# Merging the preparation stages and turning the edge sums around in a two-part graph network kernel

### What is the reference?

```python
deg = jax.ops.segment_sum(ones, dst, num_segments=n_nodes)
dinv = jnp.where(deg > 0, jax.lax.rsqrt(deg), 0.0)
msg = h[src] * (dinv[src] * dinv[dst])[:, None]
out = jax.ops.segment_sum(msg, dst, num_segments=n_nodes) + b   # twice
...
e = relu(_bn(edge_attr @ ee_w1 + ee_b1, ee_g1, ee_bb1)) @ ee_w2 + ee_b2
agg_edge = jax.ops.segment_sum(e, dst, num_segments=N)
h = h + agg_edge
z = h + jax.ops.segment_sum(h[src], dst, num_segments=N)
```

### What does the change do?

- Windows of edge sums have 128 nodes instead of 64: 208 groups instead of 220, 104 in each of the two passes.
- The one-hot is stationary and float32r. The message is split into two float32r parts, the second made by VectorE; both move as 256 columns. Sums land with nodes on partitions. VectorE joins the two halves and GpSimd adds them into `acc_edge`. A new block, `turn_edges`, transposes `acc_edge` before `add_edges`.
- The preparation's blocks up to the degrees become one. The 50 tile counts by node move to ScalarE (sign with a sum). Index rows are gathered inside, half of the centering of attributes is on VectorE, the squares of `x` are on ScalarE. The scaling of nodes goes to ScalarE, a window at a time, with transposes and table stores (in 5 parts) following in the same block.
- Seven parameter rows are loaded in `gcn_nodes` instead of at the start.

```diff
-EWIN = 64
+EWIN = 128
...
-                def count_tiles(table, parts, x, into):
...
-                for w in range(WINDOWS):
-                    count_tiles(last_all, WINDOW, node_id[:, w:w + 1], tile_of[:, w:w + 1])
...
             @block.scalar
             def _(act):
+                act.wait_ge(s_below, 1)
+                for w in range(WINDOWS):
...
+                    nc.scalar.activation(spare_cells[:, at:at + TILES], last_all[0:WINDOW], ACT.Sign, scale=-1.0,
+                                         bias=below[:, w:w + 1], accum_out=signs[:, w:w + 1]).then_inc(s_sign, 1)
...
+                for n in range(RB, len(blocks)):
+                    get_rows(n)
+                    if n - RB < DEGBUFS * DEGWIN:
+                        get_tiles(n - RB)
+                for w in range(len(blocks) - RB, DEGBUFS * DEGWIN):
+                    get_tiles(w)
+                for n in range(EARLY, FCHUNKS, 2):
+                    center_features(n)
                 for w in range(DEGBUFS * DEGWIN, WINDOWS):
                     get_tiles(w)
...
-                onehot = sb(f"onehot{layer}", [P, 2, 2 * GROUP, EWIN], F32, tail)
-                edge_msg = sb(f"edge_msg{layer}", [P, GROUP, 2, DIM], F32, tail)
+                onehot = sb(f"onehot{layer}", [P, 2, 2 * GROUP, EWIN], F32R, tail)
+                edge_msg = sb(f"edge_msg{layer}", [P, GROUP, 2, 2, DIM], F32R, tail)
+                tile_sums = sb(f"tile_sums{layer}", [P, GROUP, DIM], F32, tail)
...
-                                nc.scalar.activation(edge_msg[:].rearrange("p r c d -> p r (c d)"),
-                                                     banks[:, 2:6, 0:2 * DIM], ACT.Relu).then_inc(s_msg, 1)
+                                for h in range(2):
+                                    nc.scalar.activation(message(0, h), products(h), ACT.Relu).then_inc(s_msg, 1)
...
-                    def add_sums(e):
...
+                    def join_sums(e):
                         dve.wait_ge(s_sums, e + 1)
...
+                        if e >= 1:
+                            dve.wait_ge(s_adds, e * GROUP)
+                        v.tensor_copy(tile_sums[:], summed[:, :, 1, :]).then_inc(s_low_sums, 1)
+                        dve.wait_ge(s_low_sums, e + 1)
+                        v.tensor_tensor(tile_sums[:], tile_sums[:], summed[:, :, 0, :], ALU.add).then_inc(s_joined, 1)
+
+                    def low_parts(e):
+                        for h in range(2):
+                            dve.wait_ge(s_msg, 2 * e + h + 1)
+                            v.scalar_tensor_tensor(message(1, h), products(h), 0.0, message(0, h), ALU.max,
+                                                   ALU.subtract).then_inc(s_rest, 1)
...
+                            if 0 <= n - 4 < EDGE_GROUPS:
+                                join_sums(n - 4)
+                            if 0 <= n - 3 < EDGE_GROUPS:
+                                low_parts(n - 3)
                             if 0 <= n - 2 < EDGE_GROUPS:
                                 make_onehot(n - 2)
...
+                                    nc.gpsimd.tensor_tensor(part, part, tile_sums[:, r, :], ALU.add).then_inc(s_adds, 1)
...
                     def sum_messages(e):
-                        pe.wait_ge(s_msg, e + 1)
                         pe.wait_ge(s_hot, e + 1)
-                        if e >= 2:
-                            pe.wait_ge(s_adds, (e - 1) * GROUP)
+                        pe.wait_ge(s_rest, 2 * e + 2)
+                        if e >= 1:
+                            pe.wait_ge(s_joined, e)
                         for r in range(GROUP):
                             for c in range(2):
-                                last = nc.tensor.matmul(bank[6 + e % 2][:, r * EWIN:(r + 1) * EWIN],
-                                                        edge_msg[:, r, c, :], onehot[:, e % 2, 2 * r + c, :],
+                                last = nc.tensor.matmul(summed[:, r], onehot[:, e % 2, 2 * r + c, :], edge_msg[:, r, c],
                                                         start=(c == 0), stop=(c == 1))
...
+        def turn_edges():
...
+                            for q, w in enumerate(ws):
+                                last = nc.tensor.transpose(bank[4 + n % 4][:, q * EWIN:(q + 1) * EWIN],
+                                                           acc_edge[:, w * EWIN:(w + 1) * EWIN], ident[:])
...
-        FIRST_PART = CHUNKS_ALL - 18
+        FIRST_PART = EGROUPS // 2
```

More of the change, by code:

```diff
@@ L160, in program, with rowpar @@
         piece_sums = sb("piece_sums", [P, -(-NODES // WIDE)])
-        def rowpar(name, parts=WINDOW):
+        def rowpar(name, parts):
             return rows[0:parts, ROWS.index(name), :]
@@ L233, in program @@
         node_id = sb("node_id", [WINDOW, WINDOWS], F32, prelude)
+        rows = sb("rows", [P, len(ROWS), DIM], F32, prelude)
         lookup = sb("lookup", [WINDOW, WINDOWS + 1], F32, prelude)
@@ L247, in program @@
[L247 to L251, removed]
+        plan = ExitStack()
@@ new lines, in program @@
+        WB, CB, UB = SLOTS // P, BSLOTS // P, USLOTS // P
+        t_wide = sb("t_wide", [P, WB], F32, plan)
+        t_narrow = sb("t_narrow", [P, CB], F32, plan)
+        t_unit = sb("t_unit", [P, UB], F32, plan)
+        w_unit = sb("w_unit", [P, UB], F32, plan)
+        w_wide = sb("w_wide", [P, WB], F32, plan)
+        w_narrow = sb("w_narrow", [P, CB], F32, plan)
+        ccol = sb("ccol", [P, CB], F32, plan)
+        wcol = sb("wcol", [P, WB], F32, plan)
+        wide_idx = sb("wide_idx", [P, WB], I32, plan)
@@ new lines, in program @@
+        far_row = sb("far_row", [P, 2, P], F32, plan)
+        feat = [sb(f"feat{k}", [WINDOW, FROWS, EDIM], F32, plan) for k in range(FBUFS)]
+        pilot = sb("pilot", [WINDOW, EDIM], F32, plan)
+        block_mask = sb("block_mask", [P, P], F32, plan)
+        fold = sb("fold", [P, EDIM], F32, plan)
+        gram = sb("gram", [P, P], F32, plan)
+        gram_fold = sb("gram_fold", [P, EDIM], F32, plan)
+        cov = sb("cov", [EDIM, EDIM], F32, plan)
+        cov_w = sb("cov_w", [EDIM, DIM], F32, plan)
@@ new lines, in program @@
+        mean_row = sb("mean_row", [1, EDIM], F32, plan)
+        mean_col = sb("mean_col", [EDIM, 2], F32, plan)
+        mean_cols = sb("mean_cols", [EDIM, P], F32, plan)
+        scale_rows = sb("scale_rows", [BIASROW + 1, DIM], F32, plan)
+        shift_rows = sb("shift_rows", [BIASROW + 1, DIM], F32, plan)
+        everywhere = acc2[:].rearrange("p a n -> p (a n)")
+        last_all, wide_all = (everywhere[:, k * TILES:(k + 1) * TILES] for k in range(2))
+        narrow_all, window_all, compared = (everywhere[:, 2 * TILES + k * NTILES:2 * TILES + (k + 1) * NTILES]
+                                            for k in range(3))
@@ new lines, in program @@
+        DEG_AT = 2 * TILES + 3 * NTILES
+        deg_rows = everywhere[0:WINDOW, DEG_AT:DEG_AT + DEGBUFS * DEGWIN * SUPER]\
+            .rearrange("p (b w e) -> p b w e", b=DEGBUFS, e=SUPER)
+        dst_all, dst_next, src_all = (everywhere[0:WINDOW, DEG_AT + k * HROWS:DEG_AT + (k + 1) * HROWS]
+                                      for k in range(3))
+        int_row = everywhere[0:1, DEG_AT:]
+        last_int, end_int = (int_row[:, k * TILES:(k + 1) * TILES].bitcast(I32) for k in range(2))
@@ new lines, in program @@
+        narrow_int = int_row[:, 2 * TILES:2 * TILES + NTILES].bitcast(I32)
+        spare_cells = spare[:].rearrange("p w d -> p (w d)")
+        one_row = spare_cells[0:1]
+        last_dst, end_wide = (one_row[:, k * TILES:(k + 1) * TILES] for k in range(2))
+        end_narrow, tile_iota, last_narrow = (one_row[:, 2 * TILES + k * NTILES:2 * TILES + (k + 1) * NTILES]
+                                              for k in range(3))
+        assert 2 * TILES + 3 * NTILES <= WINDOWS * DIM and DEG_AT + 3 * HROWS <= 2 * COLS
@@ new lines, in program @@
+        JUNKS = WINDOWS * DIM // TILES
+        x_sums, x_rstd = stat[:, 0, :], stat[:, 1, :]
+        PACK = P // EDIM
+        GRAMS = FROWS // PACK
+        SUMS = 4
+        SUMCOLS = FROWS * EDIM // SUMS
+        EARLY = 10
+        PARS = 16 * (4 + len(ROWS) + len(MATS) + 1 + len(COLPARS))
+        attr_by_part = A["edge_attr_16"].rearrange("(p c r) f -> p c r f", p=WINDOW, c=FCHUNKS)
+        s_feat = [sem(f"s_feat{k}") for k in range(FBUFS)]
+        s_cent = [sem(f"s_cent{k}") for k in range(2)]
@@ new lines, in program @@
+        s_const, s_ids, s_par, s_x, s_dst, s_ints, s_rows, s_falls, s_falls_all = sems(
+            "const", "ids", "par", "x", "dst", "ints", "rows", "falls", "falls_all")
+        s_gram, s_gmat, s_gval, s_mask, s_sign, s_below, s_xmean, s_square = sems(
+            "gram", "gmat", "gval", "mask", "sign", "below", "xmean", "xsquare")
+        s_all, s_spread, s_tiles, s_degused, s_shift, s_deg, s_wt, s_wturn, s_wrow, s_back = sems(
+            "all", "spread", "tiles", "degused", "shift", "deg", "wt", "wturn", "wrow", "back")
@@ new lines, in program @@
```

(199 more changed lines are left out.)

417 lines of the change are left out of this document (157 added, 260 removed).

### What did one profiled run look like?

How to read it: one execution, slowest core, us unless ns; L and a number is a source line. 1 busy time by engine, 2 the same in 40 slices (tenths; PEclk the granted TensorE clock), 3 DMA queues, 4 the chain that set the end, 5 groups by cost and what they waited for, 6 DMA issues and landing times. The chain is left out here.

```text
span 3021.4 us, 49343 instructions
## 1 busy us (share of the span) xinstructions
PE 2090.9 (69%) x15249; PEld 1822.6 (60%) x15251; DVE 1507.1 (50%) x4011; ACT 1501.1 (50%) x1737; POOL 172.1 (6%) x98
## 2 busy tenths in 40 slices
PE   3841245555555556999999943999999922499961
PEld 1420133333333336999999943999999912499941
DVE  5974589999999982333333251333333056100001
ACT  0000101234566665666666723666666900599970
POOL 1584100000000000000000000000000010000000
PEclk9975589999999997999999976999999966799985
DMA  3321100011112224222222204222222220443303
GB/s 111 128 82 54 53 7 22 35 46 49 65 71 79 80 84 146 78 78 78 78 78 79 73 3 149 78 78 78 78 78 78 95 69 23 172 157 134 148 1 85
DMA packets 134266, 238.54 MB, mean 79 GB/s; under 512 B 24287, under 2 KB 109894, under 8 KB 127555
## 3 DMA queue, kind: packets, MB, share of 16 engines
q1 hardware_dynamic: 126580, 226.69, 21.5%
q0 software_dynamic: 7504, 9.47, 1.1%
HBM read 179.94 MB, written 56.06 MB: 78 GB/s over the span
## 5 line engine op out<-in xcount | busy, mean ns | idle before, releaser
L1264 PE MATMUL bank<-ring,parts 128*128 128x368 f32 x4998 | 909.3, 337 | 95.1 <-ACT ring L1187 75.3
L1264 PEld LDWEIGHTS bank<-ring,parts 128*128 128x128 f32 x4998 | 838.3, 190 | 124.6 <-issue 98.3
L1012 PE MATMUL bank<-hot_key,hot_low 128*128 128x400 bf16 x1968 | 405.0, 352 | 335.2 <-DVE hot_key L1031 285.4
L1031 DVE TENSOR_SCALAR hot_key<-key_iota,key_steps,worth_steps 128x400 bf16<-128x400 bf16 x1968 | 599.5, 379 | 0.0
L1187 ACT ACTIVATE ring<-raw 128x2208 fp32r<-128x2208 uint8 (+1 forms) x272 | 556.5, 2080 | 12.6 <-DMA raw<-counts 9.5
L1012 PEld LDWEIGHTS bank<-hot_key,hot_low 128*128 128x128 bf16 x1968 | 275.4, 145 | 465.3 <-issue 437.1
L1286 PEld LDWEIGHTS bank<-onehot,edge_msg 128*128 128x128 f32 x3520 | 427.0, 193 | 8.2 <-ACT edge_msg L1176 8.2
L1200 DVE TENSOR_TENSOR onehot<-node_iota,dst_steps 128x512 f32<-128x512 f32 x220 | 152.3, 692 | 555.0 <-PE bank L1286 554.9
L1286 PE MATMUL bank<-onehot,edge_msg 128*128 128x64 f32 x3520 | 421.2, 273 | 7.6 <-ACT edge_msg L1176 7.6
L1176 ACT ACTIVATE edge_msg<-bank 128x1024 f32<-128x1024 f32 x220 | 225.8, 1026 | 369.2 <-PE bank L1274 369.2
L960 ACT ACTIVATE staged<-bank 128x400 uint16<-128x400 f32 x391 | 196.2, 502 | 427.1 <-PE bank L1012 417.5
(11 more groups left out here) (215 smaller groups left out, 1129.3 us busy)
## 6 DMA issues: line engine op xcount, KB each, us to landing
raw<-counts SPq DMA_DIRECT2D x51, 2300.0 KB, 8.4
counts<-staged SPq DMA_DIRECT2D x97, 400.0 KB
attr_ring<-in_attr_tiles SPq DMA_DIRECT2D x880, 16.0 KB, 1.7
feat<-in_edge_attr SPq DMA_DIRECT2D x20, 625.0 KB
table<-nodes SPq DMA_DIRECT2D x3, 3125.0 KB
table_sb<-table SPq DMA_DIRECT2D x18, 384.0 KB, 3.5
nodes<-in_x SPq DMA_DIRECT2D x1, 3125.0 KB
x_rows<-in_x SPq DMA_DIRECT2D x1, 3125.0 KB
```

The source lines that it names most:

```text
L1012: last = nc.tensor.matmul(flat_banks[:, bass.ds(at, BLOCK)], hot_low[:, h, :, k], hot_key[:, h, k, :], start=False, stop=False, skip_group ...
L1031: last = v.tensor_scalar(hot_key[:, h, k, :], key_iota[:], key_steps[:, bass.ds(i * (2 * BATCH) + (h * BATCH + k), 1)], worth_steps[:, bas ...
L1264: last = nc.tensor.matmul(bank[g % 2][:, 0:GCOLS], parts[:, at + s, part, :], ring[:, n % CRING, s, :], start=(k == s == part == 0), stop= ...
```

### What were the times without the change?

| what | us |
|---|---|
| median of 3 runs | 3020.49 |
| profiled execution, its own time / its span | 3023.17 / 3021.4 |
| TensorE matmul / VectorE / ScalarE / GpSimd busy | 2090.9 / 1507.1 / 1501.1 / 172.1 |
| from the start to the end of `edge_w` (L552) | 273.9 |
| index rows (L608 to L679) | 275.1 to 341.3 |
| node scaling, table store, transposes (L791 to L784) | 343.3 to 361, next block's first work at 384.1 |
| count pass's first one-hot (L1027) | 389.4 |
| VectorE busy in 60:120, 120:180, 180:240, 240:300, 300:360 | 56.9, 59.0, 33.2, 30.9, 47.0 |
| edge work in the passes: L1286 matmul, L1274 matmul, L1176 relu (mean ns) | 421.2, 161.9, 225.8 (1026) |
| conversions of counts: L1187 x272, L1184 x136 (mean ns) | 556.5, 282.3 (2080, 2076) |
| transposing 50 windows (L769), 352.07 to 361.5: TensorE busy | 9.3 |

### What did the forecast say?

VectorE was to set the chunk with edge work at about 4.15 us, and the preparation was a serial line of VectorE work and gathers. Savings of 94 + 28 + 80 - 21 = 181 us gave 2840 us, 8 times in 10 between 2780 and 2905.

### Did it help?

Slower: a run takes 3.2% more time than it did.

The kernel after the change takes 3117.73 us (median of 4 runs, 3114.74 to 3120.19) against 3021.48 before (4 runs): a ratio of 1.032, 95% interval 1.031 to 1.034. It is slower by 96 us where 181 us less were forecast.

The account below looks back on a forecast made before the run.

Parts of the forecast that it names:

- a chunk of 4.15 us: Chunks with edge work: VectorE's 4.0 us plus semaphore gaps sets about 4.15, keeping 0.45 us each, 208 x 0.45 = 94 us.
- the sum: Whole kernel: 94 + 28 + 80 - 21 = 181 us saved.
- The preparation: 80 us forecast: Work before the count pass: its first one-hot moves from 389.4 to near 308 us, 80 us saved.
- the counts leave VectorE: Preparation: the 50 node counts, 51.4 us, no longer run on VectorE.
- the index rows share their block with gathers: Preparation: 66 us of index rows no longer wait for the last gathers; thirty of GpSimd's 50 gathers stay behind them.
- The eight float32r matmuls: Edge sums on TensorE: eight matmuls of 256 columns take 1.0 to 1.4 us, its chunk falling to 3.8 to 4.1 us.
- a chunk without edge work: Plain chunks: ScalarE's conversion of 2.1 us limits them to about 2.25; twelve groups fewer save 28 us.
- transposes and parameter loads: Added work: transposing 49 windows of `acc_edge` with barriers, about 17 us, and 4 us of parameter loads.
- The way named for a slower outcome: Chain product, relu, low part, sums not fitting beside the dense part: chunk 5.6 us, about 3140 us; chance of slower 0.03.

### Why was the prediction wrong?

**The main cause: a loop through one buffer that the forecast did not price.** It held that VectorE's own work, 4.0 us and gaps, would set a chunk of 4.15 us. The step that failed is that GpSimd's four adds were put at nothing. They read the buffer that VectorE's next join (the adding of the two halves of the sums) writes, so join (1.41 us), hand-off (0.25), adds (3.13) and hand-back (0.09) make a loop of 4.88 us, and the chunk took 4.89 (4.59 before): the 0.7 us by which TensorE's sums became shorter (1.83 to 1.12) were lost to a wait of VectorE for GpSimd, 202.9 us in all. With a second buffer alone the kernel took 2987.8 us, 130 us less than the change and 1% less than the kernel before; the joins then followed at 3.94 us in most chunks. VectorE's work itself had been priced well: 3.84 us from the join's start to the one-hot's end.

**Most of that loop's excess is a collision.** Of the 0.95 us between 4.89 and 3.94, about 0.75 come from one add. GpSimd's add takes 0.46 us, but 1.22 when it begins beside VectorE's one-hot, which reads two tensors in SBUF; beside the low parts (the second halves of the messages), which read one in SBUF and one in PSUM, it stays 0.46. With the one-hots left out and the single buffer kept, all four adds took 0.46 us and the chunk 4.15. The Trainium skill, "SBUF — State Buffer", section "Who interferes with whom", says that a VectorE instruction with two SBUF inputs contends with a GpSimd instruction that reads SBUF, and that one with at most one such input, outside the two-port modes that the page names, does not. Both halves agree with these rows. No GpSimd add ran in the passes before, but the preparation before held the sign, and the forecast did not use it. GpSimd's centering of a chunk of attributes, both inputs in SBUF, took 2.9 us in most cases and 8.50 when it began beside VectorE's product of two SBUF inputs (`nodes` with itself), 2.74 us of them after that product's end at 181.38:

```profile
163.36 2.90 POOL L572 TENSOR_TENSOR feat<-feat,pilot 125x1280 f32<-125x1280 f32 x1 [0.22 <-DMA feat<-in_edge_attr]
...
174.55 6.83 DVE L203 TENSOR_TENSOR spare<-nodes 125x6400 f32<-125x6400 f32 x1
175.62 8.50 POOL L572 TENSOR_TENSOR feat<-feat,pilot 125x1280 f32<-125x1280 f32 x1
```

**The starts of the two passes were not in the sum.** They cost about 25 us more each than before. The change put the attribute loads between the table loads in one queue, where an attribute load waits for TensorE and holds up the table behind it. And TensorE's sums now wait for the low parts, which VectorE makes only after the table's parts. The first chunks took 13.4 to 14.9 us each, 1.4 of them because TensorE's sums and products ran at a lower granted clock (0.62). With the table loads one chunk ahead the kernel took 3054.3 us, 63 us less.

**The preparation: 80 us forecast, 0 measured.** That the counts leave VectorE was right (46.5 us of ScalarE work), and so was that the index rows share their block with gathers. The step that failed here was to add up work on VectorE as if its inputs would be there: it now waits in order for the attribute chunks, 79.5 us. With the load of `x` moved back in the queue, 24.6 of the 80 us came back. The last attribute chunks (31 us of waits after 229 us) and the last thirty gathers (37 us) still follow each other; that rest was read from the trace and not tried.

**What held.** The eight float32r matmuls took 1.1 us (1.0 to 1.4 forecast), a chunk without edge work 2.05 (2.25), and transposes and parameter loads 23 us (21).

**The way named for a slower outcome** gave 3140 us, near the 3117.7 measured, but by another mechanism: ScalarE too late for the products. It began the relu 0.06 us after their end. A near number was no support for its reason.

The gap to the forecast is 278 us. The loop accounts for 154 of it by its length (208 x 0.74; 130 came back when it was removed), the starts for 50 and the preparation for 80. That is 284; the rest are small gains that were not forecast, as 4.7 us in the count pass. The second buffer, the table loads one chunk ahead and the later load of `x` together gave 2908.4 us, 3.6% under the kernel before.

### What carries over to other kernels?

When work moves to an idle engine, price the round trip, not only the engine: who writes the buffer next, and how long the slower partner holds it. A single buffer between two engines made a loop of both their times here; a second one broke it. Before a load moves in a shared queue, or a waiting step into the midst of another engine's list, ask what stands behind it in order.

### What did the runs show of the hardware?

A GpSimd add of 128 columns went from 0.46 to 1.22 us when it began beside a VectorE operation with two SBUF inputs, and that operation itself from 1.22 us (with GpSimd idle) to 1.31. One input in SBUF is not always safe: in the preparation of the changed kernel a VectorE operation on 128x256 numbers with one SBUF input, which turns integers into float32, took 0.35 us in most cases and 6.75 where GpSimd ran a gather and two centerings beside it (6.79 with the load of `x` moved); no run tried the cause. Issuing a small load took 46.26 us behind the 3.1 MB load of `x`, and 4.70 us at the same place in the queue once that load was moved: here the long issue time belonged to what stood ahead in the queue.
